# Layer 0's expert choices spread over VectorE's waits, and a norm of layer 1 applied by ScalarE, in a two-layer adaLN mixture-of-experts kernel

**Profile.** The page is one execution under the profiler, slowest core; times in us unless marked ns, Lnnn a source line. Parts: engine busy times, 40 slices in busy tenths (PEclk is TensorE's granted clock), DMA queues, the critical chain, the costliest instruction groups (busy, mean ns, idle before and its releaser), DMA issues.

```text
span 546.3 us, 13524 instructions
## 1 busy us (share of the span) xinstructions
PE 482.5 (88%) x4643; PEld 357.4 (65%) x4643; DVE 376.5 (69%) x1037; ACT 265.3 (49%) x693; POOL 282.4 (52%) x357
## 2 busy tenths in 40 slices
PE   7887888857999998479999999999769999999996
PEld 6555555524799998133445555555436999999975
DVE  4899999778477776237999897882674555555424
ACT  1644334111577775021466576567224666666620
POOL 4434454350645540756677875556403776667630
PEclk9899999796999999699999999999978999999999
DMA  8612343021222222124444433428310111111226
GB/s 245 218 52 83 98 122 111 12 47 32 51 74 71 72 68 50 36 85 132 107 111 122 106 110 99 115 57 256 98 49 24 45 50 49 48 48 49 47 49 211
DMA packets 52996, 47.91 MB, mean 88 GB/s; under 512 B 6768, under 2 KB 43888, under 8 KB 52928
## 3 DMA queue, kind: packets, MB, share of 16 engines
q1 hardware_dynamic: 47080, 35.47, 22.8%
q0 software_dynamic: 4768, 9.77, 7.0%
q10 hardware_dynamic: 1080, 1.79, 1.1%
HBM read 34.50 MB, written 11.47 MB: 84 GB/s over the span
## 4 chain that ended last, share of the span: by engine, by line
PE 57%; DVE 21%; issue 8%; POOL 6%; DMA 4%; ACT 3%; DVEq 0%; POOLq 0%; ACTq 0%
PE bank L819 15%; PE pair L830 12%; PE pair L819 5%; PE bank L909 4%; DVE xh L1043 3%; PE pair L889 3%; PE pair L876 2%; PE pair L790 2%; DVE probs L1067 2%; POOL rot L1854 2%; PE bank L797 2%; PE bank L806 2%; PE pair L868 1%; DVE rest L1067 1%; DVE parts L1067 1%
## 5 line engine op out<-in xcount | busy, mean ns | idle before, releaser
L1821 POOL DMA_INDIRECT probs<-h_d,src_row x78 | 74.8, 959 | 76.4 <-PE bank L806 40.2
L819 PE MATMUL bank<-probs,stack_q 128*128 128x128 f32 x708 | 92.2, 276 | 1.4 <-ACT probs L1594 1.4
L819 PEld LDWEIGHTS bank<-probs,stack_q 128*128 128x128 f32 x708 | 85.3, 192 | 2.4 <-ACT probs L1594 2.4
L830 PE MATMUL pair<-qk,stack_k 128*128 128x128 f32 x624 | 82.6, 275 | 0.2 <-DVE stack_k L1359 0.2
L830 PEld LDWEIGHTS pair<-qk,stack_k 128*128 128x128 f32 x624 | 75.8, 192 | 0.6 <-issue 0.6
L1693 ACT ACTIVATE probs<-pair 128x512 f32<-128x512 f32 x96 | 56.0, 596 | 26.2 <-PE pair L889 25.2
L1827 POOL DMA_INDIRECT ye_d<-probs,dst_row x39 | 38.6, 991 | 27.6 <-DVE probs L1350 27.6
L1897 POOL TENSOR_SCALAR_AFFINE_SELECT probs<-probs 128x512 f32<-128x512 f32 x64 | 40.5, 641 | 20.8 <-ACT probs L1693 20.6
L1735 POOL TENSOR_TENSOR rstd<-var_eps,half_neg 128x2 f32<-128x2 f32 x32 | 22.5, 708 | 52.1 <-DVE var_eps L1032 51.8
L1413 DVE TENSOR_REDUCE row_max<-pair 128x2 f32<-128x512 f32 x64 | 43.4, 686 | 6.6 <-PE pair L876 5.4
L868 PE MATMUL pair<-stack_k,stack_q 48*128 48x128 bf16 (+1 forms) x256 | 37.5, 246 | 6.6 <-DVE row_max L1413 3.2
(11 more groups left out here) (242 smaller groups left out, 1027.1 us busy)
## 6 DMA issues: line engine op xcount, KB each, us to landing
W<-in_w SPq DMA_DIRECT2D x16, 256.0 KB, 3.5
mod_bc<-mod_d SPq DMA_DIRECT2D x16, 192.0 KB, 5.0
parts_d<-parts SPq DMA_DIRECT2D x8, 384.0 KB, 3.2
ye_d<-probs SPq DMA_DIRECT2D x39, 64.0 KB, 1.8
W_up<-in_up_w SPq DMA_DIRECT2D x8, 256.0 KB, 4.2
h_d<-h_tok SPq DMA_DIRECT2D x16, 128.0 KB, 1.8
W<-in_gate_w SPq DMA_DIRECT2D x8, 256.0 KB, 4.6
W<-in_down_w SPq DMA_DIRECT2D x8, 256.0 KB, 4.7
```

What stands on the lines that cost most here:

```text
L819: i = pe.matmul(at[r % 2][:, k * P:(k + 1) * P], w_now[:, r % 2, which, k * P:(k + 1) * P], x_t[:, r % 2, :], start=True, stop=True)
L830: i = pe.matmul(Y_ROWS[r % 2], hid_t[:, r % 2, k * P:(k + 1) * P], w2_now[:, r % 2, k, :], start=(k == 0), stop=(k == FK - 1))
L1821: gp.indirect_dma_start(out=x_rows[:, n % RING, :], out_offset=None, in_=h_d[l], in_offset=bass.IndirectOffsetOnAxis(ap=src_row[:, n:n + 1 ...
```

**Starting point.**

| what | us |
|---|---|
| median of 3 runs | 550.63 |
| the runs | 546.97, 550.63, 552.54 |
| the profiled execution, its own time | 548.1 |
| its span in the profile | 546.3 |

**Task.**

```python
h = _layernorm(x, axis=-1) * (1 + ca) + sa
x = x + ga * _L0_attn_ref(h, ...)        # retention, group norm, gate
h = _layernorm(x, axis=-1) * (1 + cb) + sb
x = x + gb * _L0_ffn_ref(h, ...)         # gate_logits, top_k of 2, softmax, two experts
...
h = _layernorm(x, axis=-1) * (1 + ca) + sa
x = x + ga * _L1_attn_ref(h, ...)        # causal softmax attention in chunks of 256
h = _layernorm(x, axis=-1) * (1 + cb) + sb
x = x + gb * _L1_ffn_ref(h, ...)         # router, top_k of 2, gated experts
```

**Change tried.**

1. Layer 0 makes the choices of six batches ahead (as layer 1 does) and deals the eleven instructions out over steps 9 and 10: 2 after `group_stats`, 2 after `group_var`, 2 after the last `o_t`, 2 after the last second `norm_stats`, the other 3 after the last second norm. `routing` chooses for two batches where it chose for one.
2. The last batch's second tile is modulated by VectorE in layer 0 too; GpSimd's part shrinks from two tiles to one.
3. The first run of constant products in `routing` has 14 where it had 18, in both layers.
4. For layer 1's batches 4 to 7 VectorE's `norm_apply` in slot 5 goes. In slot 4 VectorE writes -mean*rstd of the two tiles to `gn_ve` (one instruction on 128x2), and in slot 6 ScalarE makes `xh` as rstd*x + (-mean*rstd), two ACTIVATEs of 128x128. GpSimd's inverse root waits until the `xh` of the batch before is written.

```diff
-    "gap": 4,
+    "gap": 4, "shift": NB,
...
-                constant_products(18)
+                constant_products(14)
...
+            def norm_shift(b):
+
+                ve.wait_ge(sem["rstd1_0"], base["rstd1_0"] + b + 1)
+                ve.wait_ge(sem["xh1_0"], base["xh1_0"] + 2 * b)
+                ve.scalar_tensor_tensor(out=gn_ve[:, 0:KT], in0=mv[:, 0, :, 0], scalar=-1.0, in1=rstd[:, 0, :],
+                                        op0=ALU.mult, op1=ALU.mult).then_inc(sem["shift1"], 1)
...
-            FIRST = range(0, NB - 1), range(0, NB - 2)
-            picks = [pick_choices(l, FIRST[l]) for l in range(2)]
+            FIRST = range(0, NB - 2)
+            picks = [pick_choices(l, FIRST) for l in range(2)]
...
                     norm_stats(0, 1, h)
+                    if h == NB - 1:
+                        some(picks[0], 2)
...
                 if y is not None:
-                    if y == NB - 1:
-                        some(picks[0], None)
                     read_logits(0, y)
                 if h is not None:
                     norm_apply(0, 1, h)
+                    if h == NB - 1:
+                        modulate_half(0, h)
+                        some(picks[0], None)
                 if z is not None:
                     group_stats(z)
+                    if z == NB - 1:
+                        some(picks[0], 2)
...
                     group_var(z)
+                    if z == NB - 1:
+                        some(picks[0], 2)
...
                     ve.tensor_tensor(o_t[:, z % 2, :], y_n[:, :], sgate[:, z % 6, :], ALU.mult).then_inc(sem["o_t0"], 1)
+                    some(picks[0], 2)
...
-                some(pick_choices(l, range(FIRST[l].stop, NB)), None)
+                some(pick_choices(l, range(FIRST.stop, NB)), None)
...
-                    if (s, g) in ((0, 5), (1, 9), (2, 10)) or g == 5 and s >= 3 and n is not None:
+                    if (s, g) in ((0, 5), (1, 9), (2, 10)):
                         norm_apply(1, 0, n)
+                    if g == 4 and s >= 3 and n is not None:
+                        norm_shift(n)
...
+            def norm_by_scale(b):
+                act.wait_ge(sem["shift1"], base["shift1"] + b - 3)
+                at_least(act, sem["x_t_ps1"], cnt(b - 2), base["x_t_ps1"])
+                for k in range(KT):
+                    act.activation(xh[:, 0, b % 2, k], X[:, b * KT + k, :], ACT.Identity, bias=gn_ve[:, k:k + 1],
+                                   scale=rstd[:, 0, k:k + 1]).then_inc(sem["xh1_0"], 1)
...
+                    if g == 6 and s >= 3 and b["next"] is not None:
+                        norm_by_scale(b["next"])
...
                 gp.wait_ge(sem[f"var{l}_{which}"], base[f"var{l}_{which}"] + b + 1)
+                if (l, which) == (1, 0):
+                    at_least(gp, sem["xh1_0"], 2 * b, base["xh1_0"])
...
-                n = 1 if l == 1 and b == NB - 1 else KT
+                n = 1 if b == NB - 1 else KT
```

More of the change, by code:

```diff
@@ L1084, in group_var @@
                 ve.scalar_tensor_tensor(out=gn_ve[:, 0:1], in0=gn_avg[:, 0:1], scalar=gn_avg[:, 0:1], in1=gn_avg[:, 1:2],
-                                        op0=ALU.mult, op1=ALU.subtract).then_inc(sem["gn_neg"], 1)
-                ve.wait_ge(sem["gn_neg"], b + 1)
+                                        op0=ALU.mult, op1=ALU.subtract).then_inc(sem["shift0"], 1)
+                ve.wait_ge(sem["shift0"], b + 1)
                 ve.tensor_scalar(gn_ve[:, 1:2], gn_ve[:, 0:1], -1.0, EPS, ALU.mult, ALU.add).then_inc(sem["gn_var"], 1)
```

**Effect.** The edit saved 1.1% of the run time.

The changed kernel takes 546.07 us (median of 23 runs, 541.91 to 557.86), the kernel before 552.55 beside it (23 runs, 546.97 to 560.15): ratio 0.9893, 95% interval 0.9863 to 0.9923. A second set of runs gave 545.97 and 550.92, ratio 0.9929 (0.9878 to 0.9979). The forecast was 546.3. The ratio lies across the line between my two likeliest classes, within 1% (0.68) and faster by over 1% (0.28).

The account below looks back on a forecast made before the run. TensorE held 57% of the chain and VectorE 21%, with VectorE late in layer 0's tail and near its limit in layer 1's pipeline. 1.0 + 0.7 + 2.6 = 4.3 us off 550.63 gave 546.3 us, range 542 to 551.

Parts of the forecast that it names:

- Part 1: Layer 0's tail: choices in VectorE's waits and half a norm on VectorE bring the gap instruction 1.0 us earlier (0.4 to 1.4).
- Part 2: Routing: four constant products fewer start layer 0's slot products 0.7 us earlier (0 to 0.72); layer 1 gains nothing.
- Part 3: Layer 1's pipeline: first norm of batches 4 to 7 on ScalarE shortens TensorE's waits for VectorE, 2.6 us (0.5 to 3.0).
- The sign for the whole: Prediction wrong if layer 1's pipeline from its step 3 to its end isn't at least 1.5 us shorter.
- the term taken from layer 1: Layer 0's tail: last logits read 2.84 us after the normed rows end, as in layer 1's tail.
- In layer 1 the same cut gives nothing: Layer 1's routing: TensorE already waits 0.35 us for ScalarE; later products could give 1.4 us less or 2.2 more; taken as 0.
- the wait of 0.89: Layer 1's pipeline: TensorE's wait for VectorE's row maximum behind the norm pair of 1.90 us, expected to go entirely.
- 1.14 + 0.6: Layer 1's pipeline: TensorE's wait of 1.14 us behind the pair of 3.15 goes, plus 0.6 of its later wait of 0.97.
- the pair of 0.93: Layer 1's norm pair on VectorE with no TensorE wait behind it; TensorE is the bound, so two batches' saving is hidden.
- VectorE stays caught: Rival, chance 0.20: GpSimd's masks hold the 128x2 instruction, and early pairs are caught too; gain 1.6 us, 549.0 us.
- All waits go: Rival, chance 0.22: pairs fit, all three TensorE waits go, layer 1's later products meet full clock; gain 6.1, 544.5 us.
- TensorE's clock: Rival, chance 0.08: fewer constant products leave slot and later products of both layers at 1.2 GHz; costs 6.7, 553.0 us.

Follow-up runs that it names:

- the four forms of the table: Experiment 6, experiment 7, experiment 8 and experiment 9; their layer 1 steps 3 and 4 took 29.93, 30.37, 30.02 and 29.75 us, the kernel before 32.57.
- experiment 6: Changed kernel with ScalarE applying the first norm for layer 1's batches 4 and 5 only, 6 and 7 back on VectorE: 544.18 us, ratio 0.9836.
- experiment 7: Changed kernel with ScalarE's new pair issued twice per batch, the first time into a buffer nobody reads: 543.95 us, ratio 0.983.
- experiment 9: Changed kernel with three early pairs of choices in layer 0 instead of four, the pair after the group statistics moved behind the last norm: 545.95 us, ratio 0.9928.
- experiment 4: Changed kernel with choices as before and 18 constant products, leaving only the first norm on ScalarE: 547.47 us, ratio 0.9943 to the kernel before.
- experiment 11: Changed kernel with three early pairs of choices and 8 constant products behind the slot products instead of 16: 547.05 us, ratio 0.9921.
- experiment 8: Changed kernel with VectorE's new 128x2 instruction one slot earlier, slot 3 instead of 4: 547.31 us, ratio 0.9929.
- experiment 5: Changed kernel with 18 constant products again instead of 14 ahead of the slot products, both layers: 547.42 us, ratio 0.9944.
- experiment 10: Changed kernel with 8 constant products behind the slot products instead of 16, both layers: 547.99 us, ratio 0.9961.
- the first profile of the changed kernel: Profile of the unedited changed kernel in a slow execution, 557.86 us, with granted clock 0.74 to 0.81 in steps 1 to 3 of layer 1's pipeline.
- experiment 2: Changed kernel with 18 constant products and the first norm back on VectorE, leaving only layer 0's choices and half norm: 549.05 us, ratio 0.9973.
- experiment 3: Kernel before with 14 constant products instead of 18 in both routings, nothing else changed: 551.06 us, ratio 1.0019.

**Why the prediction was right, step by step.**

**The whole.** I had 4.3 us. At a granted clock of 0.955 or more the difference is 548.8 - 544.8 = 4.0. The stages give 0.35 to 0.76 for part 1, 0 to 0.7 for part 2 in layer 0 and 2.2 to 2.8 for part 3 in the four forms of the table without a held instruction: 4.0 with 0.76, 0.64 and 2.64. That the medians lie further apart (6.5 and 5.0) is left to how often the clock sits low; no run shows that the change has a part in it. That the time came within 0.2 us of the forecast is luck: the kernel before took 552.55 beside it, 1.9 more than the median I had subtracted from, and the medians lie 2.2 further apart than I had said.

**The sign for the whole.** I had called the prediction wrong if layer 1's pipeline from its step 3 to its end isn't 1.5 us shorter. Up to the gap instruction that is 128.58 in the kernel before, but 128.68 and 130.60 in the two profiles of the changed kernel, with a granted clock of 0.82 and 0.80 in step 3. By that sign alone neither profile bears it out. Of the forms at 1.00 in steps 3 and 4, experiments 6, 7 and 9 do (126.00, 126.31, 125.71); experiments 4 and 11, with their late loads, don't (128.34, 128.25), nor does experiment 8 (127.54), whose clock was 0.89 from 375 to 390 us. So part 3 rests on these other forms at equal clock, not on the changed kernel's own profiles, and the sign had left out both the clock and the loads.

**Part 1, 1.0 predicted, 0.76 measured.** The delay was right: 0.48 for my 0.5, of which 0.33 at the first pair (0.3), caught by `h_tok`; the other three cost 0.15 together for my 0.2. Mis-sized is the term taken from layer 1, 2.84 from normed rows to logits. Here it is 121.44 - 118.37 = 3.07. In four profiles (experiments 5 to 8) it is 3.3 to 3.5, because the clock has just fallen and the router products take 0.85 to 0.99 instead of 0.58; then part 1 gives 0.35 to 0.5 (15.19 less 14.69 to 14.84). In experiment 10 the clock is down earlier, 0.69 from 111.6 to 113.0 us, and the output products take 1.01 instead of 0.71; it is 8.37 from norm to norm, which leaves 0.39 for part 1. So four of nine profiles with four early pairs give 0.76 and five less. I had costed these links of TensorE at one clock. `group_var` is 0.33 late, under the 0.5 that I had named as wrong.

**Part 2, 0.7 predicted, 0.64 measured in layer 0.** Right up to the slot products, with ends 0 and 0.65 as I gave them. At the first rows the gain is 0.5 to 0.7 where the later products run at 1.00, and 0 to 0.2 where their clock falls (table of experiment 5). "In layer 1 the same cut gives nothing" was wrong as a rule for the slot products: it was read from one execution. Two of four with 18 products lose 0.9 to 1.0 there. But at the rows it came out as I had it: no gain, both ways possible (means 16.45 with 18, 16.81 with 14). And the clock does fall below 1.00 in layer 0's later products, which I had named as a sign against me: they take 5.0 us or more in the first profile of the changed kernel and in experiments 2, 3, 4 and 9, with 18 ahead as with 14, so in layer 0 it isn't the cut.

**Part 3, 2.6 predicted, 2.64 in experiment 6.** This is the form with two batches moved; the one closest to the changed kernel, experiment 9, gives 2.82. Step 3 is 0.93 shorter (I had the wait of 0.89) and step 4 1.71 (I had 1.14 + 0.6), and the last two batches give 0.1, as the missing wait behind the pair of 0.93 said. The pair on ScalarE takes 0.87 and is covered. The 128x2 instruction takes 0.14 to 0.67 in the four forms of the table that aren't held, where I had 0.3.

**The rivals.** "VectorE stays caught" is no other world but a part of the executions: the 128x2 instruction is over 1 us, my sign of being wrong, in six of the ten profiles that have it in slot 4 (1.03 in experiment 5, the others 1.89 to 2.77). I gave it 0.20 as one outcome of all runs. In the two of these at full clock steps 3 and 4 gain 0.36, near my 0.5, but that is luck: the larger part of the loss goes with late loads (experiment 11), a term that my forecast didn't have. The Trainium skill ("SBUF — State Buffer", section "Who interferes with whom") says that a VectorE instruction with two inputs in SBUF contends with a GpSimd instruction that reads SBUF. The 2.27 us of experiment 11, which end with a mask of GpSimd, agree; the choice of 0.26 under GpSimd's reciprocal root in experiment 9 doesn't. "All waits go": they do, in experiment 6, yet of 3.00 us 2.64 are gained. "TensorE's clock": over the slot products the granted clock was 0.93 to 1.00 with 18 products ahead, 0.75 to 1.00 with 14, and 0.50 with 4, in either layer. With 4 that cost 0.6 to 1.8 in layer 0, where I had 6.7 for both layers. Its price of 0.6 for the slot products was wrong: 4.48 us at 0.50, and 4.49 at 1.00.

**What to carry to other kernels.**

A small instruction on an engine that another one can hold is priced by when it falls among the other engine's back-to-back operations, not by its size: here 0.14 us at 0.11 us into a gather's issue, 2.27 at 0.53 us into one that a subtraction and masks follow. No slot tried here is shown to be safe in every execution. And before a loss is put down to the engine that was held, look for a wait that the same step has anyway, as for the load here. And before work is pulled forward into a wait, see who is late next: three early pairs did more than four, because VectorE had 1.47 us to spare behind them.

**What was not expected.**

The slot products take 4.48 us at either level of TensorE's clock, so something else than its clock sets them; what, wasn't tried. The 16 products behind them, which nobody reads, may do work for the tiles that follow: with 8, layer 0's first tiles ran at 0.50 in one of two profiles and its tiles took 3.1 us longer, with 16 in none of twelve. And GpSimd's reciprocal root (0.55 us on one column) didn't hold a VectorE choice of 128x96 that lay wholly under it (0.26), where its modulation held the same choice to 0.71.
